# A decoder block on one core: queries transposed by DMA, and a new order of all engines' steps in the attention loop

### Which function is being tuned?

```python
def _L0_attn_ref(x, w_qkv, w_out, b_out):            # 16 heads of 8
    qkv = jnp.einsum('bsd,ed->bse', x, w_qkv)
    q, k, v = ...                                     # split in heads
    q, k = _apply_rope(q, cos, sin), _apply_rope(k, cos, sin)
    scores = jnp.einsum('bhsd,bhtd->bhst', q, k) * SCALE
    attn = jax.nn.softmax(scores, axis=-1)
    out = jnp.einsum('bhst,bhtd->bhsd', attn, v)
    return jnp.einsum('bsd,ed->bse', out, w_out) + b_out

x = _layernorm(x + _L0_attn_ref(...))
x = _layernorm(x + _L0_xattn_ref(...))   # lags by a Fourier correlation averaged over batch and channel, top 11 kept
x = _layernorm(x + _L0_ffn_ref(...))     # 8 experts, top 2, each 128 -> 256 -> 128, then a layer norm of its own
```

### Which lines change?

Queries are transposed by a DMA from the stack straight into qT, in place of PE and DVE. The pieces of the maxima and the normalised rows go from DVE to POOL, and the cosine product from POOL to DVE, which reads q and k for it from PSUM. The first tile's rotation is all on DVE. The order of every engine's steps is new, and the pipeline has one step more. The second copy of the middle piece, the kT copy and the second exponential move by one step on ACT, and the weighted sum is cut in two. The column mean of the cross query's weights and the folding of the projection into it use other banks and come later. W1 loads later and is split in the last steps, in four quarters, on ACT and POOL. The first loads are in another order, and dummy matmuls are added at the start and before and behind the transposes ahead of the experts.

```diff
-        y1 = [sb(f"y1{i}", [P, D + XC]) for i in range(2)]
+        y1 = [sb(f"y1{i}", [P, D + XC]) for i in range(DEEP)]
         st1 = sb("st1", [P, 6])
-        mv1 = [sb(f"mv1{i}", [P, 2]) for i in range(2)]
+        mv1 = [sb(f"mv1{i}", [P, 2]) for i in range(DEEP)]
         ve1 = sb("ve1", [P, 1])
-        rs1 = [sb(f"rs1{i}", [P, 1]) for i in range(2)]
+        rs1 = [sb(f"rs1{i}", [P, 1]) for i in range(DEEP)]
...
+            def q_transpose(n):
+
+                wait(sp, s["scoreT"], 2 * (n - DEEP + 1))
+                sp.wait_ge(s["mid_copy"], n + 1)
+                sp.wait_ge(s["lo"], n + 1)
+                sp.dma_start_transpose(out=qT[n % DEEP][:, :, :], in_=stack[n % 2][:, 0:H * SLOT]).then_inc(s_qT[n % DEEP], 16)
+
             def spread_maxima(n):
 
                 sp.wait_ge(s["m_T"], n + 1)
@@ -286,9 +294,11 @@
                     sp.dma_start(qT[n % DEEP][rows, :, :], mT[rows, :].unsqueeze(1).broadcast_to([H, H // 2, S]))\
                         .then_inc(s_m[n % DEEP], 16)
 
-            for k in range(B + 5):
-                if live(k - 4):
-                    spread_maxima(k - 4)
+            for k in range(B + 6):
+                if live(k - 6):
+                    spread_maxima(k - 6)
+                if live(k - 3):
+                    q_transpose(k - 3)
                 if k - 4 in range(len(late)):
...
-        maxima_slot = qkv_bank[:, QKV:QKV + S // 2].bitcast(BF16)
+        maxima_slot = out_bank[:, 2 * D:2 * D + S // 2].bitcast(BF16)
...
+        def cosine_products(eng, n):
+
+            eng.wait_ge(s["qkv_kept"], n + 1)
+            wait(eng, s["qk_rot"], n)
+            eng.tensor_tensor(rot[:, 0, :], qkv_bank[:, 0:2 * D], tab("rope_cos"), ALU.mult).then_inc(s["rope_cos"], 1)
+
+        def sine_products(eng, n):
+            eng.wait_ge(s["qkv_kept"], n + 1)
+            wait(eng, s["qk_rot"], n)
+            pairs = qkv_all[:, n, 0:2 * D].rearrange("p (h a d) -> p h a d", a=2, d=HD // 2)
+            turned = rot[:, 1, :].rearrange("p (h a d) -> p h a d", a=2, d=HD // 2)
+            sines = tab("rope_sin").rearrange("p (h a d) -> p h a d", a=2, d=HD // 2)
+            for a in range(2):
+                eng.tensor_tensor(turned[:, :, a, :], pairs[:, :, 1 - a, :], sines[:, :, a, :], ALU.mult)\
+                    .then_inc(s["rope_sin"], 1)
+
+        def rope_sum(eng, n):
+            eng.wait_ge(s["rope_cos"], n + 1)
+            eng.wait_ge(s["rope_sin"], 2 * n + 2)
+            wait(eng, s["hi"], n)
+            wait(eng, s["rest_ready"], n)
+            eng.tensor_tensor(qk[:, :], rot[:, 0, :], rot[:, 1, :], ALU.add).then_inc(s["qk_rot"], 1)
+
+        def remainder(eng, n):
+            eng.wait_ge(s["hi"], n + 1)
+            wait(eng, s["lo"], n)
+            wait(eng, s["mid_copy"], n)
+            eng.tensor_tensor(heads(rest[:, :]), heads(qk[:, :]), piece(n, 2 * HD, 0), ALU.subtract)\
+                .then_inc(s["rest_ready"], 1)
+
+        def third_piece(eng, n):
+            eng.wait_ge(s["rest_ready"], n + 1)
+            eng.wait_ge(s["mid"], n + 1)
+            eng.tensor_tensor(piece(n, HD, 4 * HD), heads(rest[:, :]), piece(n, 0, 3 * HD),
+                               ALU.subtract).then_inc(s["lo"], 1)
+
+        def pieces_of_maxima(eng, n):
+            eng.wait_ge(s["maxed"], 2 * (n + 1))
+            wait(eng, s["m_tr"], n)
+            rows = rowmax[:, :].rearrange("p (u a j) -> p u a j", u=2, a=2)
+            eng.tensor_copy(maxima_columns(0), rows).then_inc(s["max_rows"], 1)
+            eng.wait_ge(s["max_rows"], 2 * n + 1)
+            eng.tensor_tensor(maxima_columns(1), rows, maxima_columns(0), ALU.subtract).then_inc(s["max_rows"], 1)
+
+        def normal_rows(eng, n):
+            eng.wait_ge(s["rs1_ready"], n + 1)
+            eng.tensor_scalar(x1_all[:, n, :], y1[n % DEEP][:, :], mv1[n % DEEP][:, 0:1], rs1[n % DEEP][:, :],
+                              ALU.subtract, ALU.mult).then_inc(s["x1_ready"], 1)
...
-            for k in range(B + 8):
-                if live(k - 7):
-                    inverse_deviation(k - 7)
-                if live(k - 1):
-                    remainder(k - 1)
+            for k in range(B + 10):
                 if live(k - 4):
                     if k == 4:
+                        pool.wait_ge(s["m_cleared"], 1)
+                    pieces_of_maxima(pool, k - 4)
+                if k % GT == 1 and (k - 5) // GT in range(G):
+                    residual((k - 5) // GT)
+                if live(k - 10):
+                    inverse_deviation(k - 10)
+                if live(k - 1) and k > 1:
+                    remainder(pool, k - 1)
+                if live(k) and k > 0:
+                    sine_products(pool, k)
+                if live(k - 5):
+                    if k == 5:
                         pool.wait_ge(s["v_cleared"], 2)
-                    pad_v(k - 4)
-                if live(k):
-                    rope_products(k)
-                    rope_sum(k)
-                if live(k - 1):
-                    third_piece(k - 1)
-                if live(k - 2):
-                    small_columns(k - 2)
-                if k % GT == 0 and k // GT - 1 in range(G):
-                    residual(k // GT - 1)
-                if k - 18 in range(G):
-                    expand_v(k - 18)
-                if k >= 12 and k % GT == 0:
-                    cross_residual(k // GT - 3)
-            cross_residual(G - 1)
+                    pad_v(k - 5)
+                if live(k - 10):
+                    normal_rows(pool, k - 10)
+                if live(k) and k > 0:
+                    rope_sum(pool, k)
+                if live(k - 1) and k > 1:
+                    third_piece(pool, k - 1)
+                if live(k - 5):
+                    small_columns(k - 5)
+                if k - 19 in range(4):
+                    w1_low_piece(k - 19)
+                if k - 21 in range(G):
+                    expand_v(k - 21)
+                if k == 21:
+                    cross_residual(0)
+                if k == 22:
+                    cross_residual(1)
+                if k == 23:
+                    cross_residual(2)
             pool.wait_ge(s["late_w"], 16 * n_late)
...
             pre(0)
+            cross_residual(G - 1)
             pre(1)
...
+            act.dma_start(wqkv[:, 0:3 * D], a["wqkvT"]).then_inc(s["attn_w"], 16)
             act.dma_start(xwq[:, :], a["xwq"]).then_inc(s["cross_w"], 16)
             act.dma_start(table[:, 0:n_rope], a["tables"][:, 0:n_rope]).then_inc(s["rope_tables"], 16)
             act.dma_start(table[:, n_rope:n_first], a["tables"][:, n_rope:n_first]).then_inc(s["first_ident"], 16)
-            act.dma_start(xbq, a["bq"].partition_broadcast(P)).then_inc(s["cross_w"], 16)
+            act.dma_start(xbq, a["bq"].partition_broadcast(P)).then_inc(s["cross_b"], 16)
 
             def background_load(k):
 
                 if k == 0:
-                    act.dma_start(w1[:, :].rearrange("d (e f) -> d e f", e=E), a["w1"].rearrange("e d f -> d e f"))\
-                        .then_inc(s["w1_in"], 16)
+                    act.dma_start(x_ext[:, :, 0:D], a["x"].rearrange("b s d -> s b d")).then_inc(s["x_nat"], 16)
                 elif k == 1:
                     act.dma_start(table[:, n_first:], a["tables"][:, n_first:]).then_inc(s["late_tables"], 16)
                 elif k == 2:
                     load(act, 3)
                 elif k == 3:
-                    act.dma_start(x_ext[:, :, 0:D], a["x"].rearrange("b s d -> s b d")).then_inc(s["x_nat"], 16)
+                    act.dma_start(w1[:, :].rearrange("d (e f) -> d e f", e=E), a["w1"].rearrange("e d f -> d e f"))\
+                        .then_inc(s["w1_in"], 16)
...
-                wait(act, s["q_tr"], n - 1)
+                wait(act, s["k_tr"], n - 1)
+                if n >= 2:
+                    act.wait_ge(s_qT[(n - 2) % DEEP], 16 * landed(n - 2))
...
-                act.activation(piece(n, 5 * HD, 5 * HD), heads(rest[:, :]), ACT.Copy).then_inc(s["mid"], 1)
+
+            def second_copy(n):
+                act.activation(piece(n, 5 * HD, 5 * HD), heads(rest[:, :]), ACT.Copy).then_inc(s["mid_copy"], 1)
...
-            for k in range(B + 5):
+            for k in range(B + 6):
+                if live(k - 2):
+                    second_copy(k - 2)
+                if live(k - 3):
+                    kT_copy(k - 3)
+                if live(k - 6):
+                    softmax_exp(k - 6, 1)
                 if live(k - 1):
                     first_piece(k - 1)
-                if live(k - 2):
-                    kT_copy(k - 2)
                 if live(k):
                     keep_qkv(k)
                 background_load(k)
-                if k in (2, 3):
-                    w1_high_piece(k - 2)
-                if live(k - 5):
-                    softmax_exp(k - 5, 0)
                 if live(k - 4):
                     mT_copy(k - 4)
                 if live(k - 5):
```

(187 more changed lines are left out.)

63 lines of the change are left out of this document (23 added, 40 removed).

### Where does the old version spend its time?

The page is one execution under the profiler, slowest core; times in us unless marked ns, Lnnn a source line. Parts: engine busy times, 40 slices in busy tenths (PEclk is TensorE's granted clock), DMA queues, the critical chain, the costliest instruction groups (busy, mean ns, idle before and its releaser), DMA issues.

```text
span 290.6 us, 7351 instructions
## 1 busy us (share of the span) xinstructions
PE 234.6 (81%) x2734; PEld 191.7 (66%) x2734; DVE 194.6 (67%) x539; ACT 137.2 (47%) x222; POOL 146.4 (50%) x249
## 2 busy tenths in 40 slices
PE   1645678998997998657776799999999999999910
PEld 1434466776775776545535669988997899789910
DVE  0012567899998798885464164698868887884794
ACT  1355467777787585533212475119412940292000
POOL 3566685788879675433121103534643364333552
PEclk9999979999999899995799799999999999999985
DMA  6734433110011011000000000000100010001001
GB/s 165 214 113 123 123 94 87 21 27 12 12 17 19 0 21 15 11 11 11 0 0 3 0 0 2 0 0 1 38 3 1 0 36 0 0 0 38 0 0 37
DMA packets 15311, 9.14 MB, mean 31 GB/s; under 512 B 5776, under 2 KB 14000, under 8 KB 15280
## 3 DMA queue, kind: packets, MB, share of 16 engines
q1 hardware_dynamic: 10384, 3.77, 6.3%
q10 hardware_dynamic: 4896, 4.95, 5.9%
HBM read 6.62 MB, written 1.05 MB: 26 GB/s over the span
## 4 chain that ended last, share of the span: by engine, by line
PE 45%; issue 16%; DVE 15%; ACT 7%; POOL 5%; DMA 2%; DVEq 1%; POOLq 0%; ACTq 0%; SPq 0%
PE scoreT_pair L847 8%; PE score_pair L847 7%; PE bank L861 6%; PE scoreT_pair L861 6%; PE bank L712 3%; PE bank L681 3%; ACT early L545 3%; DVE x_ext L1144 3%; PE bank L716 3%; ACT kT_all L540 2%; DMA qT_all<-mT 2%; DVE scaled L1130 2%; POOL rs L374 2%; PE score_pair L662 1%; PE scoreT_pair L675 1%
## 5 line engine op out<-in xcount | busy, mean ns | idle before, releaser
L910 DVE TENSOR_REDUCE rowmax<-score_pair 128x8 f32<-128x1024 f32 x32 | 39.0, 1220 | 8.2 <-PE score_pair L662 8.2
L545 ACT ACTIVATE early<-scoreT_pair 128x1024 f32<-128x1024 f32 x32 | 32.8, 1026 | 17.0 <-PE scoreT_pair L675 16.9
L466 POOL TENSOR_TENSOR four<-scaled 128x512 f32<-128x512 f32 x16 | 20.4, 1277 | 35.9 <-DVE scaled L1130 35.9
L861 PE MATMUL bank<-w,early 128*128 128x128 f32 x256 | 30.1, 276 | 0.0
L861 PE MATMUL scoreT_pair<-w,early 128*128 128x128 f32 x256 | 29.9, 275 | 0.0
L861 PEld LDWEIGHTS bank<-w,early 128*128 128x128 f32 x256 | 29.5, 192 | 0.3
L861 PEld LDWEIGHTS scoreT_pair<-w,early 128*128 128x128 f32 x256 | 29.2, 192 | 0.0
L847 PE MATMUL score_pair<-x2T_part,w_part 128*128 128x512 f32 x96 | 27.7, 419 | 1.5 <-DVE x2T_part L1113 1.5
L712 PE MATMUL bank<-early,v_pad 128*32 128x128 f32 x512 | 28.8, 301 | 0.1
L716 PE MATMUL bank<-early,table 128*32 128x128 f32 x512 | 28.0, 294 | 0.0
L681 PE MATMUL bank<-ident,stack 128*128 128x128 bf16 x256 | 22.5, 239 | 6.9 <-POOL stack L365 6.9
(11 more groups left out here) (166 smaller groups left out, 486.9 us busy)
## 6 DMA issues: line engine op xcount, KB each, us to landing
w<-in_w ACTq DMA_DIRECT2D x1, 1024.0 KB, 7.9
qT_all<-mT SPq DMA_DIRECT2D x32, 32.0 KB, 2.3
out<-qkv_all SPq DMA_DIRECT2D x3, 256.0 KB, 2.3
early<-in_xT ACTq DMA_DIRECT2D x1, 512.0 KB, 4.1
early<-in_ctxT ACTq DMA_DIRECT2D x1, 512.0 KB, 5.4
table<-in_tables ACTq DMA_DIRECT2D x1, 405.0 KB, 5.9
table<-in_tables ACTq DMA_DIRECT2D x1, 256.0 KB, 3.1
early<-in_xT SPq DMA_DIRECT2D x1, 256.0 KB, 5.9
```

The lines of the kernel that those rows point to most:

```text
L466: pool.tensor_tensor(four[:, :], scaled[:, n % 2, 0, :], scaled[:, n % 2, 1, :], ALU.add)\
L545: act.activation(prob[n % 2][:, 2 * u:2 * u + 2, :, :], scoreT_pair[:, :].rearrange("p (i j s) -> p i j s", i=2, j=QUAD), ACT.Exp, scale=S ...
L861: mm = pe.matmul(expert_bank[k % 4][:, e4 * D:(e4 + 1) * D], hT[:, f, n * P:(n + 1) * P], w2[:, f, :], start=(c == 0), stop=(c == CH - 1))
L910: dve.tensor_reduce(rowmax[:, H // 2 * u:H // 2 * (u + 1)], score_pair[:, :].rearrange("p (r t) -> p r t", t=S), AX_X, ALU.max).then_inc(s ...
```

### How long did it take before?

| | before |
|---|---|
| median of 3 runs | 293.64 us (293.58 to 296.63) |
| the profiled execution's own time | 292.44 us |
| span of its profile | 290.6 us |
| busy in the span | PE 234.6 (81%), DVE 194.6 (67%), POOL 146.4 (50%), ACT 137.2 (47%) |
| first and last row maximum of the attention loop start at | 29.8 and 128.7 us |
| last normalised row of the loop ends at | 146.4 us |
| first hidden matmul of the experts starts at | 161.9 us |

### Did it help?

Change in run time: -6.1%.

| | before | after |
|---|---|---|
| median | 295.11 us (293.58 to 296.63, 4 runs) | 277.16 us (276.18 to 278.08, 4 runs) |
| ratio | | 0.939, 95% interval 0.932 to 0.947 |
| the profiled execution's own time, span | 292.44, 290.6 us | 278.08, 276.1 us |

What follows compares the result with a forecast made beforehand. The prediction took DVE to bound the loop before and ACT after. Gains of 5.5 us in steps, 2 in stalls or start each, and 1 from dummies, less 3 in the drain, made 7.5 us: 286 us, range 277 to 299.

Steps and rivals of the forecast that it cites:

- The loop is bound by DVE: Attention loop before the change: DVE and the waits around it set the step, with about 6.1 us of DVE work per tile.
- The 6.1 us of DVE work: Loop before: row maxima, qT copy, normalised rows, reciprocal and small operations of one tile; the change would leave 4.9 us.
- ACT becomes the bound, 5.8 us: Loop after the change: exponentials, kT copy and other copies on ACT make 5.5 us a step, with gaps 5.8.
- The term for the loop: Attention loop: a gain of 0.35 us a step, 5.5 us in sixteen steps, and 2 us of stalls.
- The DMA transpose: Loop: PE loses eight transposes, about 0.6 us a step, and DVE the qT copy of 0.68 us.
- the feared side: Loop: 10 us DMA transposes land after their stack buffer's next use; steps about 8 us, kernel about 320 us.
- The start: Start of the kernel: two W1 subtractions leave DVE and the first tile's rotation moves to DVE, gaining 2 us.
- The drain: Behind the loop's last tiles: a pipeline one step deeper adds about 3 us.
- The dummy matmuls: Behind the loop: added dummies let the first hidden matmuls run faster, counted as a gain of 1 us.

### Why was the prediction right, and where it was not?

The prediction was 286 us, with a range from 277 to 299 and a chance of 0.72 for faster. The direction was right, the gain of 18 us is more than double the 7.5 that was counted, and the mechanism was the wrong one. That the median of 277.16 us lies inside the range, 0.16 us above its lower end, is luck: the terms that were summed are not what brought it there.

The main cause of the outcome is the new order of the engines' steps. With only the order (and the first loads, the first tile on DVE, the dummy matmuls and the maxima's other PSUM bank that go with it) and with q's transposes, the split of work between DVE and POOL and W1 all as before, the kernel took 276.73 us, as much as with the whole change, 277.16 (ratios to before 0.948 and 0.939, with overlapping intervals). Against the trace of before, this kernel gains 3.8 us up to tile 5, 6.0 in the loop and 6.2 in the drain, and loses 0.2 behind it.

In the loop, a steady step of before, 6.02 us, was a loop of waits between PE and ACT that their program orders closed: kT copy, q/k/v copy, exponential, transposed scores, projection and weighted sum, scores, k transposes. The order alone brings it to 5.70 us, with PE busy in 98% of it; with the DMA transposes too, PE runs through, 15.46 us of work in 15.46 us, 5.15 us a step. Another 3.2 us of the loop were a single long step of before, 9.21 us, in which POOL ran a residual of the cross attention ahead of what DVE waited for, and PE's granted clock then was 0.55 (93.4 to 97.2 us). With the order alone no step from tile 5 on is longer than 6.1 us. This share is read from the traces; the residual wasn't moved by itself.

That the rest of the change adds nothing to the order is a balance: the DMA transposes give 4.3 us, and what was added to POOL's queue takes about as much in the drain.

**"The loop is bound by DVE" failed.** This is the step of the prediction that was wrong. In the changed kernel, moving the pieces of the maxima and the normalised rows back to DVE left the step at 5.16 us and the kernel faster, at 271.59 us. And taking the q transposes and the qT copy off PE and DVE in the old order left the step at exactly 6.02 us, with DVE's work down from 5.45 to 4.83 us a step, at 299.04 us for the kernel. The 6.1 us of DVE work had been summed from durations; back-to-back instructions overlap in the records, and in the very window of 6.02 us DVE was busy only 5.42. (The rows cited for the two pieces of the maxima don't show them; their means are 0.34 and 0.20 us, near the 0.5 that was taken.) The chain of waits of before had the loop, and the prediction didn't read it.

**"ACT becomes the bound, 5.8 us" failed** for the same reason: ACT's durations sum to 5.5 us, but in the changed kernel it is busy 14.26 us in three steps, 4.75 each, and PE bounds, with 5.15 us where 5.1 were foreseen for it. The term for the loop, 0.35 us in each of sixteen steps and 2 us of stalls, measured 0.87 us a steady step, and 11.4 us in the ten steps from tile 5 to tile 15 (63.9 us, now 52.5).

**The DMA transpose** was priced at PE's 0.6 us and DVE's 0.68 a step, and on the feared side at 10 us of latency. It lands after a median of 3.4 us. In the new order it is worth 0.41 us a step: with q transposed by PE again the step is 5.57 us and the kernel takes 281.43. In the old order it is worth nothing, since it shortened nothing on the loop of waits. The feared side, a landing later than the next use of the stack buffer, shows almost only at the start, where ACT waited 4.2 us for one.

**The start**, put at 2 us, brought 5.3 at tile 5. The reason given, W1 leaving DVE, is wrong: with W1 early and on DVE again, its load having changed places with x's, tile 5 came 1.4 us sooner still. With the order alone it came at 48.73 us, which is 3.8 of the 5.3 us; which part of the order, the first loads or the first tile's rotation on DVE gives them wasn't tried apart. They came in spite of a lower clock: from 10 to 20 and from 20 to 30 us the granted clock was 0.54 and 0.63, where it was 1.00 before. Whether the dummy matmuls at the start, after which it fell, have to do with it wasn't tried.

**The drain**, put at a loss of 3 us for one more step, lost 0.6, but what it holds was not foreseen: with the order alone it is 6.2 us shorter than before (23.9 us, at a granted clock of 1.00 where it was 0.83), and the work given to POOL makes it long again. In the changed kernel DVE's last statistics end at 119.07 us, and DVE waits 11.3 us for the last normalised row, while POOL works off what had piled up in its order: in this stretch the last of W1's four low quarters and two residuals at 1.26 us, three copies of v at 0.61, and rows at 0.83; three more quarters came between 108.8 and 116.3 us. With W1 early the cross queries, which wait for the last row, start 6.3 us sooner, at 271.11 us for the kernel; with the rows and the pieces of the maxima on DVE 7.4 us sooner, at 271.59. So two parts of the change cost some 6 us each, taken singly; both undone with the DMA transpose kept wasn't tried.

**The dummy matmuls** were put at a gain of 1 us. In the changed kernel it takes 18.9 us from the cross queries to the first hidden matmul, where it took 15.5, and from there to the end 126.9 where it was 128.7, a net loss of 1.6 us. The six hidden matmuls at the front, 2.90 us before, start faster (1.95 us as a group), and the granted clock over the 13.7 us from there is 1.00 where it was 0.88, but PE first works off 3.4 us of dummies at 143.34 and 2.6 more at 147.21. About half of the 3.4 us lost ahead of the experts is the long drain's: PE had been idle for 8.7 us when the drain ended, the granted clock of the next 4.9 us was 0.50, and four dummies took 3.4 us in them. In two kernels with the same dummies and a clock of 1.00 there (the order alone, and the rows and pieces back on DVE) the way to the experts took 17.2 us, and from there to the end 127.2 and 127.1. So the dummies took about 1.7 us and returned about as much. A kernel without them wasn't run, so this is the traces' reading alone.

**What stays open.** Which single move of the order cuts the loop wasn't isolated, nor how much of the order's shorter drain is the clock. The one try, putting the first transposed scores and the first exponential ahead of the k transposes and the kT copy, closed another loop of 6.39 us over the PSUM bank that the maxima shared with q, k and v, and took 302.56 us.

### What carries over to other kernels?

In a pipeline over several engines, follow the chain of waits through one whole step before summing any engine's work: if the same instructions come round after exactly one step, only what lies on that loop, or an order that cuts it, shortens the step, and work taken off elsewhere gives nothing (here PE lost 0.45 us of work a step and DVE 0.62, and the step stayed at 6.02 us). When the loop is cut, sum busy time from windows, not from durations, to find the next bound. And give background work to an engine by what stands behind it in that engine's queue: one residual of 1.27 us on POOL stood in the longest step of the old loop, and W1's quarters, whose early place had cost the loop nothing that shows, stood in front of the last rows.

### What did the runs show of the hardware?

Sixteen DMA transposes of 128x1024 bfloat16 elements, from SBUF to SBUF, landed after a median of 3.4 us, and each took SP about 1.3 us to issue:

```profile
qT_all<-stack SPq DMA_TRANSPOSE x16, 3.4
```

In the loop that is hidden, but not at the start: ACT waited 4.2 us and PE 3.8 us at 25.5 us of the changed kernel, where the DMA engines were also loading inputs and weights. In the loop's steady steps the DMA share rose from 0.14 (52.50 to 64.54 us of before) to 0.41.

The same normalised row took POOL 0.83 us and DVE 0.35 us in the median, 0.41 in the mean, and W1's subtraction took POOL 1.27 us for 512 columns and DVE 1.22 us for 1024. The Trainium skill's page "GPSIMD Engine Reference", section "Engine selection", puts GPSIMD at about half VectorE's speed for elementwise work on two inputs; the trace agrees for the subtraction (2.1 times). It puts work on one input at roughly line rate; the row, one tensor and two scalars per partition, differs here, at 2.0 to 2.4 times, and the measurement decides.
